# Moving the loads and buffers ahead of the attention, and the norm behind the first experts, in a hybrid attention, expert and state-space kernel

**Trace summary.** One profiled execution on the slowest core, in us unless ns is written; L12 is line 12 of the kernel. 1 busy time (PEld: TensorE's weight loads), 2 busy tenths in 40 slices (PEclk: granted clock), 3 DMA queues, 4 the chain that ended last, 5 costly groups with the idle time before them and its releaser, 6 DMA issues. The chain is left out here.

```text
span 627.1 us, 20784 instructions
## 1 busy us (share of the span) xinstructions
PE 527.9 (84%) x7916; PEld 346.2 (55%) x7916; DVE 448.8 (72%) x1671; ACT 342.1 (55%) x739; POOL 194.0 (31%) x169
## 2 busy tenths in 40 slices
PE   3525999999999999999997696879969968789695
PEld 2313666666666666666664653446645435456462
DVE  6522777777677777777775458888867788889767
ACT  2522666666667666666665522777721525687323
POOL 4016232333332222333300513026812430068322
PEclk9966999999999999999999787999988989999969
DMA  7974433344444433344400800010000100100001
GB/s 205 271 221 128 102 95 93 91 114 122 122 116 109 111 90 100 87 120 122 122 5 2 247 6 0 1 33 8 3 2 1 33 1 1 25 15 4 1 2 34
DMA packets 40302, 46.50 MB, mean 74 GB/s; under 512 B 7104, under 2 KB 31936, under 8 KB 40256
## 3 DMA queue, kind: packets, MB, share of 16 engines
q1 hardware_dynamic: 40256, 45.88, 27.7%
HBM read 38.66 MB, written 7.21 MB: 73 GB/s over the span
## 5 line engine op out<-in xcount | busy, mean ns | idle before, releaser
L680 PE MATMUL psum<-rel,qd 128*32 128x256 f32 (+9 forms) x2048 | 126.3, 348 | 19.0 <-DMA qs<-q_parts 18.7
L518 POOL TENSOR_TENSOR qd<-qr,cst 128x512 f32<-128x512 f32 (+1 forms) x32 | 76.2, 2381 | 185.5 <-DMA qr<-q_late 164.7
L720 PE MATMUL psum<-cst,pr 128*128 128x128 f32 x640 | 98.3, 284 | 0.4 <-ACT pr L625 0.4
L634 ACT ACTIVATE pt<-psum 128x128 f32<-128x128 f32 (+3 forms) x128 | 55.7, 435 | 70.1 <-PE psum L720 67.1
L720 PEld LDWEIGHTS psum<-cst,pr 128*128 128x128 f32 x640 | 67.7, 140 | 27.9 <-issue 24.2
L583 DVE COPY pt<-psum 128x128 f32<-128x128 f32 (+3 forms) x128 | 62.4, 487 | 19.6 <-PE psum L720 18.6
L577 DVE TENSOR_REDUCE negm<-psum 128x1 f32<-128x32 f32 (+9 forms) x160 | 52.6, 340 | 32.8 <-PE psum L699 23.6
L680 PEld LDWEIGHTS psum<-rel,qd 128*32 128x32 f32 x2048 | 45.7, 111 | 49.0 <-issue 19.1
L693 PE MATMUL psum<-ks,qs 96*32 96x32 bf16 (+15 forms) x1024 | 68.8, 283 | 0.0
L625 ACT ACTIVATE pr<-pr,negm 128x352 f32<-128x352 f32 (+2 forms) x96 | 59.1, 647 | 8.6 <-DVE negm L565 8.5
L628 ACT ACTIVATE pr<-psum,negm 128x32 f32<-128x32 f32 (+9 forms) x160 | 56.0, 404 | 13.7 <-DVE negm L577 12.9
(11 more groups left out here) (189 smaller groups left out, 886.0 us busy)
## 6 DMA issues: line engine op xcount, KB each, us to landing
qr<-q_late SPq DMA_DIRECT2D x16, 768.0 KB, 6.7
rel<-in_relx SPq DMA_DIRECT2D x16, 272.0 KB, 6.8
qr<-q_late SPq DMA_DIRECT2D x16, 256.0 KB, 4.1
q_parts<-qpt SPq DMA_DIRECT2D x12, 256.0 KB, 4.7
qs<-q_parts SPq DMA_DIRECT2D x16, 192.0 KB
cum_l<-in_head_sel SPq DMA_DIRECT2D x8, 384.0 KB, 7.4
qs<-q_parts SPq DMA_DIRECT2D x16, 128.0 KB
k_parts<-kpt SPq DMA_DIRECT2D x12, 128.0 KB, 5.0
```

Source lines behind the costliest of these rows:

```text
L518: nc.gpsimd.tensor_tensor(qd[i][:, blocks, :].rearrange("p k (b a) -> p b k a", a=QB), qr[i][:, :, :].rearrange("p b (k a) -> p b k a", a= ...
L634: nc.scalar.activation(pt[t][:, :, r, :], t_bank[m % T_BANKS][:, 0:(t + 1) * P].rearrange("p (j m) -> p j m", m=P), ACT.Copy).then_inc(ev[ ...
L680: last = nc.tensor.matmul(to[row:row + 32, 0:hi - lo], qd[i][:, first // QB, 32 * c:32 * c + 32], rel[i][:, N - first + lo:N - first + hi] ...
L720: last = nc.tensor.transpose(t_bank[m % T_BANKS][:, j * P:(j + 1) * P], pr[n][:, j * P:(j + 1) * P], ident)
```

**Starting point.**

- runs, us: 629.12, 628.63, 623.13; median 628.63
- profiled execution, us: 628.88, span 627.1
- mean granted TensorE clock: 0.939 of full
- TensorE busy: 527.9 us, 84% of the span
- VectorE busy: 448.8 us, 72%
- ScalarE busy: 342.1 us, 55%
- GpSimd busy: 194.0 us, 31%
- moved by DMA: 46.50 MB

**Task.**

```python
x = x + attn_a(_layernorm(x), Wq, Wk, Wv, Wp, bp, rel_embed)   # softmax(((q k^T) + srel(q, rel)) / sqrt(8) - mask) v, then Wp
x = x + ffn(_layernorm(x), gate_w, expert_w)                   # x + expert_w[argmax(gate_w x)] x
x = x + attn_b(_layernorm(x), W_in, conv_w, conv_b, dt_bias, A_log, norm_w, norm_b, W_out)
x = x + ffn(_layernorm(x), gate_w, expert_w)

# in attn_b, what the change touches:
zxbcdt = u @ W_in
xBC = silu(_causal_dwconv(zxbcdt[..., DI:DI + CONV_DIM], conv_w, conv_b))
dt = softplus(zxbcdt[..., -NH:] + dt_bias)
A_cum = cumsum(A * dt)                                         # within chunks of 64
```

**Modification.** In `project` and at the start of `attend`: qk and kpt get four places and xn and xnT lie in buffers of the attention, and ScalarE no longer waits for stores. The weights of the later stages are issued behind the loads of head 1. Of the first three sequences the query parts are stored by one DMA and the key parts by three, all after the low part. Of head 0, the f32 queries of three sequences are loaded ahead of the last sequence's stores, and its parts are loaded in two halves (of each pair of sequences), from the queues of SyncE and of ScalarE. In `mix`: behind the first experts VectorE computes a scale and an offset, those of the first sequence after the first of the last three groups of expert sums, and ScalarE applies them; TensorE turns the second sequence after the second convolution product; the dt steps on VectorE move one step of j back.

```diff
+def load_keys(engine, k_parts, a, h, i, js, done):
+
+    kp_h, row = k_parts.rearrange("s h i d j n -> h s i d j n"), 0
+    for part, count in enumerate(Q_PARTS_WITH):
+        rows = slice(row, row + count * 2 * HD)
+        row += count * 2 * HD
+        engine.dma_start(a.ks[i][rows, js.start:js.stop, :],
+                         bass.AP(k_parts.tensor, kp_h[h][part, 0:1, 0:1, js.start:js.start + 1, 0:1].offset,
+                                 [[0, count], [2 * N, 2 * HD], [1, (js.stop - js.start) * N]])).then_inc(done, 16)
+
+
+def load_query_parts(engine, q_parts, a, h, i, js, done):
+
+    qp_h, row = q_parts.rearrange("s i (h d) j n -> h s i d j n", d=HD), 0
+    for part, count in enumerate(Q_PARTS_WITH):
+        rows = slice(row, row + count * 2 * HD)
+        row += count * 2 * HD
+        engine.dma_start(a.qs[i][rows, js.start:js.stop, :],
+                         bass.AP(q_parts.tensor, qp_h[h][0, 0:1, 0:1, js.start:js.start + 1, 0:1].offset,
+                                 [[P * 4 * N, count * 2], [4 * N, HD], [1, (js.stop - js.start) * 2 * N]])).then_inc(done, 16)
+
+
+def load_row_of_queries(sp, q_late, a, r, lo, hi):
+
+    rows = q_late.rearrange("(h d) b n -> h d b n", d=HD)[0]
+    return sp.dma_start(a.qr[0][:, r, lo:hi], bass.AP(q_late.tensor, rows[0:1, r:r + 1, lo:lo + 1].offset, [[0, QB], [NB * (N + 1), HD], [1, hi - lo]]))
...
+    qp3 = q_parts.rearrange("s i r j n -> j i r s n")
...
-        xn = tmp("xn", [P, NB * NT, D])
-        xnT = tmp("xnT", [P, RING, N])
-        qk = tmp("qk", [P, 2, RING, N])
+        xn = a.pt[3][:, :, :, :].rearrange("p j r m -> p (j r) m")
+        xnT = a.pt[2][:, 0:RING, :, :].rearrange("p j r m -> p j (r m)")
+        qk = tmp("qk", [P, 2, NB, N])
         rest = tmp("rest", [P, 2, RING, N])
 
         qpt = tmp("qpt", [P, NB, 3, N // QB, 2, QB], bf16)
-        kpt = tmp("kpt", [P, 3, RING, N], bf16)
+        kpt = tmp("kpt", [P, 3, NB, N], bf16)
...
-            return kpt[:, s, b % RING, :]
+            return kpt[:, s, b, :]
...
-        STORES = 2 * 3
+        STORES = [1 + 3, 1 + 3, 1 + 3, 2 * 3]
+        EVEN, ODD = slice(0, 1), slice(1, 2)
...
-                for dst, src in weights:
-                    sp.dma_start(dst, src).then_inc(w_ok, 16)
                 for b in range(NB):
                     sp.wait_ge(qk_copied, 2 * b + 1)
-                    sp.dma_start(ql[place(b)][:, 1:N + 1], qk[:, 0, b % RING, :]).then_inc(late_stored[b], 16)
+                    sp.dma_start(ql[place(b)][:, 1:N + 1], qk[:, 0, b, :]).then_inc(late_stored[b], 16)
+                    if b < NB - 1:
+                        sp.wait_ge(low_ok, 2 * b + 1)
+                        sp.dma_start(qp3[b % 2, b // 2], qpt[:, b, :, :, :, :].rearrange("p s k c a -> p s (k c a)")).then_inc(stored[b], 16)
+                        sp.wait_ge(low_ok, 2 * b + 2)
+                        for s in range(3):
+                            sp.dma_start(kp[b % 2, b // 2, s], kpt[:, s, b, :]).then_inc(stored[b], 16)
+                        continue
+                    sp.wait_ge(rel_in, 16 * HP)
+                    sp.wait_ge(zero_stored, 16)
+                    for e in range(NB - 1):
+                        sp.wait_ge(late_stored[e], 16)
+                    for r in range(NB - 1):
+                        load_row_of_queries(sp, q_late, a, r, 0, N).then_inc(a.early_in, 16)
                     for s, part_ok in enumerate((hi_ok, mid_ok, low_ok)):
                         sp.wait_ge(part_ok, 2 * b + 1)
                         sp.dma_start(qp[b % 2, b // 2, s], qpt[:, b, s, :, :, :].rearrange("p k c a -> p (k c a)")).then_inc(stored[b], 16)
                         sp.wait_ge(part_ok, 2 * b + 2)
-                        sp.dma_start(kp[b % 2, b // 2, s], kpt[:, s, b % RING, :]).then_inc(stored[b], 16)
-                sp.wait_ge(rel_in, 16 * HP)
-                sp.wait_ge(zero_stored, 16)
-                for b in range(NB):
-                    sp.wait_ge(late_stored[b], 16)
-
-                for k in range(2):
-                    load_queries(sp, q_late, a, 0, 0, k).then_inc(a.q_in[0][k], 16)
-                for b in range(NB):
-                    sp.wait_ge(stored[b], 16 * STORES)
+                        sp.dma_start(kp[b % 2, b // 2, s], kpt[:, s, b, :]).then_inc(stored[b], 16)
+                sp.wait_ge(late_stored[NB - 1], 16)
+                for k, (lo, hi) in enumerate(((0, FIRST * QB), (FIRST * QB, N))):
+                    load_row_of_queries(sp, q_late, a, NB - 1, lo, hi).then_inc(a.q_in[0][k], 16)
+                for b in (1, 3):
+                    sp.wait_ge(stored[b], 16 * STORES[b])
+                load_keys(sp, k_parts, a, 0, 0, ODD, a.ready[0])
...
-                    if b >= RING:
-                        act.wait_ge(late_stored[b - RING], 16)
-                        act.wait_ge(stored[b - RING], 16 * STORES)
-                        act.wait_ge(low_ok, 2 * (b - RING) + 2)
                     for i in range(2):
                         act.wait_ge(qk_ok, 2 * b + i + 1)
 
-                        nc.scalar.activation(qk[:, i, b % RING, :], bank[2 + b % RING * 3 + i][:, :], ACT.Copy,
+                        nc.scalar.activation(qk[:, i, b, :], bank[2 + b % RING * 3 + i][:, :], ACT.Copy,
                                              scale=float(HD) ** -0.5 if i == 0 else 1.0).then_inc(qk_copied, 1)
...
+                for b in (0, 2):
+                    act.wait_ge(stored[b], 16 * STORES[b])
+                load_keys(act, k_parts, a, 0, 0, EVEN, a.even_in)
+                load_query_parts(act, q_parts, a, 0, 0, EVEN, a.even_in)
+                for b in (1, 3):
+                    act.wait_ge(stored[b], 16 * STORES[b])
+                load_query_parts(act, q_parts, a, 0, 0, ODD, a.ready[0])
...
     def load_parts(sp, h, i):
-
-        row = 0
-        for part, count in enumerate(Q_PARTS_WITH):
...
+        load_keys(sp, k_parts, a, h, i, slice(0, 2), ready[i])
+        load_query_parts(sp, q_parts, a, h, i, slice(0, 2), ready[i])
...
-            for i in range(HP):
-                if i:
-                    for k in range(2):
-                        load_queries(sp, q_late, a, i, i, k).then_inc(q_in[i][k], 16)
+            for i in range(1, HP):
+                for k in range(2):
+                    load_queries(sp, q_late, a, i, i, k).then_inc(q_in[i][k], 16)
                 load_parts(sp, i, i)
+            for dst, src in weights:
+                sp.dma_start(dst, src).then_inc(w_ok, 16)
...
+            pool.wait_ge(a.early_in, 16 * (NB - 1))
...
+            pe.wait_ge(a.even_in, 16 * 2 * len(Q_PARTS_WITH))
             steps(pe, step)
...
-        sd, rs = tmp("c_sd", [P, GT]), tmp("c_rs", [P, GT])
...
-                        pool.wait_ge(xn_ok, (g * LNS * GB + b + 1) * NT)
+                        pool.wait_ge(xs_ok, (g * GB + b + 1) * NT)
...
+                    def norm_scale(b):
+                        e = g * LNS * GB + b
+                        dve.wait_ge(sd_ok, e + 1)
+                        nc.vector.reciprocal(rs[:, b * NT:(b + 1) * NT], sd[:, b * NT:(b + 1) * NT]).then_inc(rs_ok, 1)
+                        dve.wait_ge(rs_ok, e + 1)
+                        nc.vector.scalar_tensor_tensor(out=off[:, b * NT:(b + 1) * NT], in0=mv[:, b * NT:(b + 1) * NT, 0], scalar=-1.0,
+                                                       in1=rs[:, b * NT:(b + 1) * NT], op0=ALU.mult, op1=ALU.mult).then_inc(sh_ok, 1)
...
-                    def add_experts(f, b):
+                    def add_experts(f, b, turns=(0, 1, 2)):
                         q = (g * FFNS + f) * GB + b
                         dve.wait_ge(arg_ok, q * 5 + 5)
                         dve.wait_ge(base_ok, q + 1)
-                        for turn, (k, tiles) in enumerate(TURNS):
+                        for turn in turns:
+                            k, tiles = TURNS[turn]
...
-                    add_experts(0, 1)
-                    norm_apply(1, 0)
+                    add_experts(0, 1, (0,))
+                    norm_scale(0)
+                    add_experts(0, 1, (1, 2))
                     dve.wait_ge(acc_ok, (g * FFNS * GB + 2) * TERMS_B)
                     norm_stats(1, 1)
-                    norm_apply(1, 1)
+                    norm_scale(1)
...
                         if j == 0:
-                            for i in range(DT_ABS):
+                            dt_step(0)
+                        if j == 1:
+                            for i in range(1, DT_ABS):
                                 dt_step(i)
-                        if j == 1:
+                        if j == 2:
                             for i in range(DT_ABS, DT_STEPS):
                                 dt_step(i)
...
+                    def norm_apply(b):
+                        act.wait_ge(sh_ok, g * GB + b + 1)
+                        for n in range(b * NT, (b + 1) * NT):
```

(36 more changed lines are left out.)

**After the run.** The edit cost 1.4% of the run time.

The changed kernel takes 637.11 us (median of four runs, 635.68 to 638.68) against 628.59 us: a ratio of 1.0137 with a 95% interval of 1.0096 to 1.0179. It is slower by 8.5 us; 630.0 was forecast, with 636.5 as the upper bound. Of the executions behind the medians in this document one was slow, 631.33 us of the kernel with the dt chain moved back (its other three took 620.32 to 621.35); the median of 620.95 us counts it, the ratio leaves it out.

What follows compares the result with a forecast made beforehand. The prediction took transfers to bound the start and the late dt chain to delay each mix pass: 628.6 - 6.3 + 8.6 = 630.9, stated as 630.0 us because the start might gain more; range 621.5 to 636.5.

Steps and rivals of the forecast that it cites:

- That start and mix pull against each other: Whole kernel: the start was to gain 6.3 us, the two passes of the mix to lose 8.6 us in all.
- The start, forecast as 6.3 us: Before TensorE's first attention product: last store lands near 43, issue and landing 4 to 5 us, product at about 47.7.
- The first taps about 3 us sooner: Mix: because ScalarE normalizes early, the first convolution taps start about 3 us sooner.
- The chain ends 4.3 us late in each pass: Mix: VectorE's 7.0 us dt chain, now behind the j = 2 taps, ends at 406.4, 4.3 us later.
- Everything behind the chain moves by the same amount: Mix: running sums, their store, loads and log_decay hang on the chain, so plus 4.3 us each pass.
- The sum: Whole kernel: 628.6 - 6.3 + 8.6 = 630.9 us, stated as 630.0 since the start may gain more.

**Why the prediction was wrong.**

The main cause of the outcome is the place of the dt chain. In the changed kernel VectorE computes the long part of dt (7.0 us of small operations) behind the convolution taps of the row group j = 2. These wait for ScalarE, which has the Exp of dt, a table load, four gates and only then the last tap of j = 2 in its program. VectorE idles 5.50 us for it, and only then the chain begins on which TensorE's running sums, their way through DRAM and log_decay hang, the first product that reads them back. With the long part of the chain put back to where it was and all else kept, the kernel took 620.95 us in place of 637.11; with nothing but the new order put into the kernel before, it took 648.52 us against 629.27.

- **That start and mix pull against each other:** held. The changed start alone gave 624.79 us (3.9 us faster), the changed mix alone 644.31 us (15.6 us slower).
- **The start, forecast as 6.3 us:** the term was mis-sized. The first attention product began at 50.83 and not 47.7, 3.2 us ahead of 54.03. The forecast had the last store landed at 43; the loads that wait for it were issued from 43.92 on. The step that failed is the tail behind it, put at 4 to 5 us for issue and landing together: it took 6.9 us (43.92 to 50.83), 2.36 us to issue three loads one after another (ScalarE issues three more beside them) and 4.55 us from there to the first product. The rows of the kernel after (timeline: start us, us, instructions):

```profile
43.92 2.36 SPq L223 DMA_DIRECT2D ks<-k_parts  x3
46.96 1.28 SPq L249 DMA_DIRECT2D qr<-q_late  x2
...
50.83 0.34 PE L715 MATMUL psum<-rel,qd 128*32 128x32 f32 x8 [20.90 <-DMA ks<-k_parts]
```

  The next head's 1 MB of queries is sent from 46.96 on; whether it slows the parts was not tried. With the parts of the first three sequences stored as they were ready, on top of the new start alone, the kernel took 622.57 us and its first product began at 49.26.
- **The first taps about 3 us sooner:** better than forecast. From the first experts to the first taps it took 22.57 us in place of 26.78, and 3.4 us less in the second pass. ScalarE's norm, with the later turn on TensorE that goes with it, costs nothing and looks like a gain: under the new order and the old start the kernel took 644.31 us with it and 648.52 without, with the long part of the chain where it was and the new start 620.95 with it and 624.79 without. Each difference is near the scatter.
- **The chain ends 4.3 us late in each pass:** mechanism right, cost a little too high. From the first taps to its end the chain took 20.12 us in both passes in place of 13.03 and 12.71; the earlier taps pay back 4.2 and 3.4 us of that, so the chain ended 2.9 and 4.0 us late within its pass.
- **Everything behind the chain moves by the same amount:** this is the step that failed in the mix. From the end of the chain to log_decay it took 18.14 us in place of 15.59 and 15.55, 2.6 us more in each pass, which the forecast had at zero. Most of it is TensorE's clock. Idle for 6.61 us, TensorE came back at a lower one: 0.78 and 0.79 granted in the stretches 392 to 400 and 400 to 408, where the kernel before had 1.00, between the levels of 1.2 and 2.4 GHz. Eight products for the running sums took 1.92 us in place of 1.06. The Trainium skill, "TensorE: Matmul & The Clock Gate", section "What's actually happening", has the array at the lower level after idle time and at the higher one after sustained work; the trace agrees: 0.78 in the stretch with the idle time, and 1.00 again from 416 us on, behind the work from 399.4 on. The taps of j = 3, which stand behind the first steps of the running sums in VectorE's program, began 7.73 us after the chain's end (399.34 to 407.07) in place of 5.93 us (402.12 to 408.05). In the kernel before:

```profile
402.18 1.06 PE L1610 MATMUL psum<-cst,dA 128*32 128x128 f32 x8 [0.78 <-DVE dA L1188]
...
408.05 2.29 DVE L1138 SCALAR_TENSOR_TENSOR xbc<-psum,cw_sb,xbc 128x511 f32<-128x511 f32 x3
```

  And in the kernel after:

```profile
401.97 0.68 DVE L1191 TENSOR_TENSOR cum_rest<-psum,cum_k 32x512 f32<-32x512 f32 x1 [2.63 <-ACT cum_k L1452]
...
407.07 2.30 DVE L1185 SCALAR_TENSOR_TENSOR xbc<-psum,cw_sb,xbc 128x511 f32<-128x511 f32 x3
```

  With six products that nobody reads put into the gap, all else as in the change, the clock was 1.00 there and the 7.73 us fell to the 5.93 us of before; to log_decay it took 16.58 and 16.04 us. That VectorE has no taps left to work at during the round trip over ScalarE lengthens its wait (2.63 us for 0.4 before), but by the same run it does not delay the taps of j = 3. The 1.0 and 0.5 us that are left of the 2.6 stand ahead of log_decay as a longer wait for the loads of the running sums (2.44 us for 1.45 in the first pass); why, stays open. The time of that kernel, 636.28 us, can't be told from 637.11: the second pass kept its 2.1 us, the first lost 1.5 of its 1.6 again on the way to the second. The low clock is a consequence of the order, and taking it away alone does not bring the loss back.
- **The sum:** forecast -6.3 + 8.6 = +2.3 us, taken down to +1.4 for a start that might gain more, which it did not; measured +8.5. In the profiled pair the sum is +6.6: the start has -5.0, of which 3.2 at the first product and 1.8 in the attention, which scatters by that much between kernels with the same start, and the mix +11.6 (from 282.2 to 293.9 us). The other 1.9 us lie between this pair of executions and the medians.

The waits of VectorE from 375 to 420 us in the kernel after (total, times, longest) show the place at once:

```profile
DVE xbc L1185 <- ACT xbc L1463: 5.8, 2, 5.5
DVE cum_rest L1191 <- ACT cum_k L1452: 3.1, 2, 2.6
DVE cum_k L1195 <- ACT cum_k L1457: 2.7, 1, 2.7
```

In the kernel before (380 to 420 us) the same three are:

```profile
DVE xbc L1138 <- ACT xbc L1414: 1.5, 1, 1.5
DVE cum_k L1148 <- ACT cum_k L1408: 1.4, 1, 1.4
...
DVE cum_rest L1144 <- ACT cum_k L1403: 0.4, 1, 0.4
```

**What to carry to other kernels.**

When an engine runs its program in order, look for each piece of work at what its turn waits for and what waits for its result: a long chain whose result others need (here 7.0 us for dt) belongs in the time in which its engine would wait for another one, and work that waits for the other engine belongs behind it. Here moving it one place back cost 16 us in two passes (620.95 to 637.11), twice the 8 us that all the rest of the change gained. When a change has several parts, time each part alone: here the start gains 3.9 us, the norm on ScalarE about as much again, and the order loses 16, and the sum told only of the loss.

**What the runs showed of the hardware that was not expected.**

- Keeping TensorE busy through a gap, with six products that nobody reads, moved the low clock and did not remove it: 1.00 from 392 to 408 us, then 0.79 from 416 to 424 us, a stretch that has 1.00 in the kernel after. The kernel with the chain moved back shows 0.79 from 408 to 416 us too, with TensorE busy for 7.20 of 8 us there, behind 2.17 us of waiting for a load.
- ScalarE's change of tables between Exp and Silu took what the load takes. In the kernel after (timeline):

```profile
384.65 0.42 ACT L1480 ACTIVATE xd<-xd 128x256 f32<-128x256 f32 x1 [1.28 <-DVE xd L1216]
385.08 1.28 ACT L1448 ACT_TABLE_LOAD   x1
386.37 1.81 ACT L1448 ACTIVATE zs<-psum 128x512 f32<-128x512 f32 x3
```

  The gate begins 0.01 us behind the end of the load. The Trainium skill, "ScalarE: Activation LUTs", section "What ACT_TABLE_LOAD costs", has about 1283 ns for the load and 1380 ns of draining, 2.66 us in all; the trace agrees on the load and shows 1.3 us for the whole change, so here the measurement decides.
